# A two-layer transformer block on eight cores: the first group's weights, rounding and rotation in another order

**Trace summary.** The page is one execution under the profiler, slowest core; times in us unless marked ns, Lnnn a source line. Parts: engine busy times, 40 slices in busy tenths (PEclk is TensorE's granted clock), DMA queues, the critical chain, the costliest instruction groups (busy, mean ns, idle before and its releaser), DMA issues.

```text
span 341.4 us, 6827 instructions; the slowest of 8 cores (337.3 to 341.4 us)
## 1 busy us (share of the span) xinstructions
PE 326.4 (96%) x2189; PEld 265.5 (78%) x2189; DVE 235.6 (69%) x745; ACT 209.1 (61%) x547; POOL 166.6 (49%) x160
## 2 busy tenths in 40 slices
PE   8969999999999999999999999999999999989993
PEld 3749778796877869779687878887998867749992
DVE  2578888898888897888853125754176878634974
ACT  3266978889888897878874402573435888812430
POOL 0634147259577686837310331069855994401431
PEclk9989999999999999999999999998999999999987
DMA  7359511223102011110111100402153222000000
GB/s 181 111 164 273 182 43 37 76 60 81 59 24 62 21 34 62 31 58 18 39 58 33 33 0 0 156 0 101 40 187 121 61 67 61 2 2 0 4 0 31
DMA packets 10707, 21.96 MB, mean 64 GB/s; under 512 B 3632, under 2 KB 4272, under 8 KB 10288
## 3 DMA queue, kind: packets, MB, share of 16 engines
q1 hardware_dynamic: 10672, 21.53, 20.9%
HBM read 21.00 MB, written 0.52 MB: 63 GB/s over the span
## 4 chain that ended last, share of the span: by engine, by line
PE 76%; DVE 8%; POOL 7%; issue 6%; ACT 2%; POOLq 0%; DVEq 0%; ACTq 0%
PE bank L405 11%; PE bank L374 9%; PE bank L419 8%; PE bank L390 7%; PE bank L339 7%; PE bank L1003 6%; PE bank L1589 5%; POOL a_qk L765 3%; PE bank L362 3%; PE bank L1283 3%; PE bank L1270 3%; PE bank L136 2%; PE bank L1031 2%; PE bank L1305 2%; PE bank L1602 1%
## 5 line engine op out<-in xcount | busy, mean ns | idle before, releaser
L536 ACT ACTIVATE a_probs<-bank,a_nmax 128x256 f32<-128x256 f32 (+3 forms) x128 | 66.6, 531 | 13.3 <-DVE a_nmax L632 11.1
L632 DVE CUSTOM_DVE_ANT_0 bank<-bank,mask_rows 128x256 f32<-128x256 f32 (+3 forms) x128 | 60.6, 507 | 9.3 <-PE bank L374 8.9
L374 PE MATMUL bank<-a_k_t,a_q_t 128*128 128x256 f32 (+2 forms) x256 | 62.1, 351 | 2.4 <-ACT a_probs L536 1.2
L765 POOL TENSOR_TENSOR a_qk<-a_q_cos,a_q_sin 128x320 f32<-128x320 f32 x32 | 28.0, 876 | 48.1 <-DVE a_q_sin L624 48.1
L544 ACT COPY a_probs_t<-bank 128x512 f32<-128x512 f32 x64 | 36.6, 588 | 22.7 <-PE bank L390 21.5
L390 PE MATMUL bank<-ident,a_probs 128*128 128x128 f32 x320 | 47.5, 276 | 0.0
L374 PEld LDWEIGHTS bank<-a_k_t,a_q_t 128*128 128x128 f32 x256 | 38.6, 192 | 7.1 <-issue 4.9
L390 PEld LDWEIGHTS bank<-ident,a_probs 128*128 128x128 f32 x320 | 38.7, 142 | 4.8 <-ACT a_probs L536 1.2
L339 PE MATMUL bank<-a_w_qkv,x_t 128*128 128x384 f32 x192 | 40.0, 347 | 0.9 <-issue 0.9
L405 PE MATMUL bank<-a_probs_t,a_v 128*64 128x512 f32 (+3 forms) x256 | 38.0, 439 | 0.1
L339 PEld LDWEIGHTS bank<-a_w_qkv,x_t 128*128 128x128 f32 x192 | 32.8, 190 | 2.1 <-issue 1.1
(11 more groups left out here) (173 smaller groups left out, 632.0 us busy)
## 6 DMA issues: line engine op xcount, KB each, us to landing
a_spread<-a_by_row SPq DMA_DIRECT2D x16, 256.0 KB
a_w_raw<-in_w_qkv SPq DMA_DIRECT2D x8, 384.0 KB, 6.3
w_raw<-in_w_experts SPq DMA_DIRECT2D x5, 512.0 KB, 3.6
a_ug_raw<-in_w_ug SPq DMA_DIRECT2D x8, 256.0 KB, 8.6
a_w_out<-in_w_o SPq DMA_DIRECT2D x1, 2048.0 KB, 14.5
raw_room<-in_w_experts SPq DMA_DIRECT2D x4, 512.0 KB, 4.6
down<-in_w_dp SPq DMA_DIRECT2D x1, 1024.0 KB, 7.9
raw_room<-in_w_qk SPq DMA_DIRECT2D x1, 1024.0 KB, 6.0
```

The source lines that it names most:

```text
L374: mm = pe.matmul(s_bank[c][:, col:col + wide], q_t[:, h, t * P:(t + 1) * P], k_t[m][:, 0:wide], start=(m == 0 and (t, col) == tiles[0]), s ...
L536: e = act.activation(probs[:, h % 2, PROB_AT[t]:PROB_AT[t] + w], s_bank[c][:, col:col + w], ACT.Exp, bias=nmax[:, h % 2, t:t + 1], scale=- ...
L632: m = dve.tensor_tensor_reduce(at, at, mask_rows[:, T - (t + 1) * P:], -1.0, -MASKED, ALU.add, ALU.min, nmax[:, h % 2, t:t + 1])
L765: pool.tensor_tensor(qk[:, t, 0:QK, :].rearrange("p h d -> p (h d)"), q_cos[:, t % 2, :], q_sin[:, t % 2, :], ALU.add)
```

**Timings so far.**

| what | value |
|---|---|
| time, median of 3 runs | 342.18 us (341.8 to 342.38) |
| the profiled execution's own time | 343.26 us |
| its span on the slowest core (core 2) | 341.4 us |
| spans of cores 0 to 7 | 341.1, 340.6, 341.4, 340.3, 340.5, 339.2, 337.9, 337.3 us |
| mean granted TensorE clock of cores 0 to 7 | 0.982, 0.982, 0.978, 0.983, 0.983, 0.988, 0.996, 0.998 |
| PE busy | 326.4 us, 96% of the span |
| DVE, ACT, POOL busy | 235.6, 209.1, 166.6 us |
| chain that ended last | PE 76%, DVE 8%, POOL 7%, issue 6%, ACT 2% |

**Reference program.**

```python
# first attention: B, T, D = 4, 512, 256; HQ, HK, DH = 32, 8, 64
q = (x @ Wq).reshape(B, T, HQ, DH).transpose(0, 2, 1, 3)
kv = (x @ Wkv).reshape(B, T, 2, HK, DH)          # k = kv[:, :, 0], v = kv[:, :, 1]
k, v = repeat(k, 4), repeat(v, 4)                # four query heads share a key head
q = q * cos + rotate_half(q) * sin
k = k * cos + rotate_half(k) * sin
scores = einsum('bhqd,bhkd->bhqk', q, k) * DH ** -0.5, masked above the diagonal
out = softmax(scores) @ v                        # then out @ Wo
x = layernorm(x + attention0(x))
x = layernorm(x + ffn0(x))                       # Walsh-Hadamard transforms around two products
x = layernorm(x + attention1(x))
x = layernorm(x + moe1(x))                       # 8 experts, top 2, and a shared one
```

**Modification.** The first group's weights are issued ahead of x and rounded ahead of it; x is rounded, and its rest taken, in two halves of columns. For each of the first group's four tiles, VectorE and GpSimd first take the key and query heads 2 and 3 (`take_first`, `add_first`), and later query heads 0 and 1 (`take_late`, `add_late`), in the order of tiles 0, 3, 1, 2. The early turns go into the banks t_bank[0] and t_bank[1]; the late ones, into pv_bank, stand behind the second group's first tile of projection. In this group alone, heads 2 and 3 count as heads 0 and 1 from the turn on, and `chunk` puts their output where `w_out` wants it. The fourth tile is projected into s_bank[1] in place of s_bank[2]. The first tiles' sums of products are no longer staggered. The fillers are 13, 4 and 6 matmuls in place of 16 + 8, 6 and 5. The second group's projection waits for the rotation of the late heads of tile 0 in place of all four heads' rests, ScalarE rounds the third group's weights later, and GpSimd takes the rest of the second group's weights between the second and the third late sum. `rest_k` and `rest_q` are `rest_qk` taken apart. The diff is cut to its core.

```diff
             OUT_CHUNKS = HQ * DH // P
             EARLY = OUT_CHUNKS - 3
             AT_SLOT = [EARLY * n // TT for n in range(TT + 1)]
-            first_bank = (misc, pv_bank, t_bank[2], s_bank[2])
+            first_bank = (misc, pv_bank, t_bank[2], s_bank[1])
+            first_turn_bank = (t_bank[0], t_bank[1], pv_bank)
+            AT_TURN = (HEADS, 0, 2)
+            AT_FIRST_TURN = (HEADS, 2, 0)
+            LATE_TAKES = (0, 3, 1, 2)
+            FIRST_TAKES = 2 * TT
+
+            def taken_by(i, t):
+
+                return FIRST_TAKES + (i - 1) * TT + t + 1
+
+            def chunk(i, n):
+
+                return i * 2 + (n if i else 1 - n)
+
+            def bank_of_turn(i, n):
+                return qk_bank[n] if i else first_turn_bank[n]
+
+            def x_half(t, n):
+                return t[:, :, n * HALF:(n + 1) * HALF]
             def project_bank(i, t):
                 return misc if i else first_bank[t]
...
+                load_group(0)
                 sp.dma_start(x_raw, x_cols).then_inc(x_in, 16)
-                load_group(0)
                 sp.dma_start(rope[:], c_rope).then_inc(rope_in, 16)
                 sp.dma_start(ident[:], c_ident).then_inc(consts_in, 16)
                 sp.dma_start(mask_rows[:, T - P:], c_mask).then_inc(consts_in, 16)
...
                     if t == 0:
                         pe.wait_ge(w_split, i + 1)
-                        pe.wait_ge(q_t_ready, i * HEADS)
+                        if i == 1:
+                            pe.wait_ge(rotated, TT + 1)
+                        else:
+                            pe.wait_ge(q_t_ready, i * HEADS)
                     pe.wait_ge(v_read, i * TT + t)
-                    project_terms(i, t, TERMS).then_inc(projected, 1)
+                    project_terms(i, t, 0, len(TERMS)).then_inc(projected, 1)
                 def turn_qk(i, n):
-                    pe.wait_ge(qk_ready, i * TT + TT)
-                    at = HEADS if n == 0 else 2 * (n - 1)
+                    pe.wait_ge(qk_ready, taken_by(i, TT - 1))
+                    at = AT_TURN[n]
                     if n == 2:
                         pe.wait_ge(v_read, i * TT + TT)
-                    elif i:
+                    else:
                         pe.wait_ge(taken[n], (i - 1) * HEADS + 3)
                     for t in range(TT):
                         src = qk[:, t, at:at + 2, :].rearrange("p h r -> p (h r)")
                         mm = pe.transpose(qk_bank[n][:, t * P:(t + 1) * P], src, ident[:])
                     mm.then_inc(qk_turned[n], 1)
+
+                def turn_first(t, n):
+                    at = AT_FIRST_TURN[n]
+                    mm = pe.transpose(first_turn_bank[n][:, t * P:(t + 1) * P],
+                                      qk[:, t, at:at + 2, :].rearrange("p h r -> p (h r)"), ident[:])
+                    if t == TT - 1:
+                        mm.then_inc(qk_turned[n], 1)
...
                 pe.wait_ge(zeros_ready, 1)
-                keep_clock(pe, s_bank[0], 16)
-                pe.wait_ge(x_rounded, 1)
-                keep_clock(pe, s_bank[0], 8)
+                keep_clock(pe, s_bank[0], 13)
                 pe.wait_ge(w_rounded, 1)
-                for t in range(TT + 1):
-                    if t < TT:
-                        project_terms(0, t, TERMS[:1])
-                    if t == 1:
-                        pe.wait_ge(w_split, 1)
-                        pe.wait_ge(x_t_ready, 1)
-                    if t:
-                        project_terms(0, t - 1, TERMS[1:]).then_inc(projected, 1)
+                for t in range(TT):
+                    pe.wait_ge(x_rounded, t // 2 + 1)
+                    project_terms(0, t, 0, 1)
+                    pe.wait_ge(w_split, 1)
+                    project_terms(0, t, 1, 2)
+                    pe.wait_ge(x_t_ready, t // 2 + 1)
+                    project_terms(0, t, 2, 3).then_inc(projected, 1)
                 pe.wait_ge(consts_in, 16 * CONSTS)
-                keep_clock(pe, s_bank[0], 6)
-                pe.wait_ge(v_read, TT)
+                keep_clock(pe, s_bank[0], 4)
                 for t in range(TT):
                     pe.wait_ge(qk_ready, t + 1)
-                    for n, at in enumerate((HEADS, 0, 2)):
-                        mm = pe.transpose(qk_bank[n][:, t * P:(t + 1) * P], qk[:, t, at:at + 2, :].rearrange("p h r -> p (h r)"), ident[:])
-                        if t == TT - 1:
-                            mm.then_inc(qk_turned[n], 1)
-                keep_clock(pe, s_bank[0], 5)
-                for c in (2, 0, 1):
-                    score(0, 0, c)
+                    for n in range(2):
+                        turn_first(t, n)
+                keep_clock(pe, s_bank[0], 6)
+                score(0, 0, 2)
+                score(0, 0, 0)
+                pe.wait_ge(rotated, TT + 2)
+                pe.wait_ge(v_read, TT)
+                score(0, 0, 1)
                 for i in range(G0):
                     def beside(t):
...
                     beside(0)
+                    if i == 0:
+                        pe.wait_ge(qk_ready, FIRST_TAKES)
+                        for t in range(TT):
+                            turn_first(t, 2)
                     turn(i, 0, 0)
                     score(i, 1, 1)
...
                 def take_pv(i, n):
                     act.wait_ge(pv_done, i * 2 + n + 1)
-                    act.copy(o_t[:, i * 2 + n, :], pv_bank[:]).then_inc(pv_taken, 1)
-
+                    act.copy(o_t[:, chunk(i, n), :], pv_bank[:]).then_inc(pv_taken, 1)
+
+                round_weights(0)
                 act.wait_ge(x_in, 16)
-                act.copy(x_t[0][:], x_raw).then_inc(x_rounded, 1)
-                round_weights(0)
-
-                def take_first_values(t):
+                for n in range(2):
+                    act.copy(x_half(x_t[0], n), x_half(x_raw, n)).then_inc(x_rounded, 1)
+                for t in range(TT):
                     act.wait_ge(rotated, t + 1)
                     act.copy(v[:, 0, t, :], project_bank(0, t)[:, QK_COLS:COLS]).then_inc(v_read, 1)
-
-                for t in range(TT):
-                    take_first_values(t)
-                    if t == 1:
-                        round_weights(1)
-                for n in range(3):
-                    round_qk(0, n)
+                round_weights(1)
+                round_qk(0, 0)
+                round_qk(0, 1)
                 exp(0, 0, 2)
                 for i in range(G0):
                     exp(i, 0, 0)
-                    if i + 2 < G0:
+                    if 0 < i < G0 - 2:
                         round_weights(i + 2)
                     exp(i, 0, 1)
                     if i:
                         round_ug(i - 1)
+                    else:
+                        round_qk(0, 2)
+                        round_weights(2)
                     take_turned(i, 0, 0)
                     if i:
...
-                    cos = rope[:, 0, t:t + 1, :].to_broadcast([P, QK, DH])
-                    sin_lo = rope[:, 1, t:t + 1, 0:hd].to_broadcast([P, QK, hd])
-                    sin_hi = rope[:, 1, t:t + 1, hd:DH].to_broadcast([P, QK, hd])
-                    by_cos = q_cos[:, t % 2, :].rearrange("p (h d) -> p h d", h=QK)
-                    by_sin = q_sin[:, t % 2, :].rearrange("p (h d) -> p h d", h=QK)
+                def rotate(src, t, lo, hi, ring):
+
+                    n, hd = hi - lo, DH // 2
+                    src = src[:, lo * DH:hi * DH].rearrange("p (h d) -> p h d", h=n)
+                    cos = rope[:, 0, t:t + 1, :].to_broadcast([P, n, DH])
+                    sin_lo = rope[:, 1, t:t + 1, 0:hd].to_broadcast([P, n, hd])
+                    sin_hi = rope[:, 1, t:t + 1, hd:DH].to_broadcast([P, n, hd])
+                    by_cos = q_cos[:, ring, lo * DH:hi * DH].rearrange("p (h d) -> p h d", h=n)
+                    by_sin = q_sin[:, ring, lo * DH:hi * DH].rearrange("p (h d) -> p h d", h=n)
                     dve.tensor_tensor(by_cos, src, cos, ALU.mult)
                     dve.tensor_tensor(by_sin[:, :, 0:hd], src[:, :, hd:DH], sin_lo, ALU.mult)
-                    dve.tensor_tensor(by_sin[:, :, hd:DH], src[:, :, 0:hd], sin_hi, ALU.mult).then_inc(rotated, 1)
-                    if i:
-                        dve.tensor_copy(v[:, i % V_RING, t, :], project_bank(i, t)[:, QK_COLS:COLS]).then_inc(v_read, 1)
+                    return dve.tensor_tensor(by_sin[:, :, hd:DH], src[:, :, 0:hd], sin_hi, ALU.mult)
+
+                def take_first(t):
+                    dve.wait_ge(projected, t + 1)
+                    after(dve, qk_ready, t - 1)
+                    rotate(first_bank[t], t, 2, QK, t % 2).then_inc(rotated, 1)
+
+                def take_late(n):
+
+                    dve.wait_ge(v_read, LATE_TAKES[n] + 1)
+                    dve.wait_ge(qk_ready, TT + n - 1)
+                    rotate(first_bank[LATE_TAKES[n]], LATE_TAKES[n], 0, 2, n % 2).then_inc(rotated, 1)
+
+                def take_qk(i, t):
+
```

(133 more changed lines are left out.)

**Estimate beforehand.** The prediction took a chain of short steps to bind the first 24 us, and TensorE from then on. Gains of 2.0 and 0.4 us made 2.4, so 342.18 became about 339.7 us, range 337.6 to 341.7.

**Effect.** Slower: a run takes 4.2% more time than it did.

| | before | after |
|---|---|---|
| time, median of 6 runs each | 342.0 us (341.58 to 342.41) | 356.68 us (355.97 to 358.73) |
| ratio, 95% interval | | 1.042 (1.0394 to 1.0446) |
| the profiled execution's own time | 343.26 us | 356.05 us |
| its span, slowest core | 341.4 us (core 2) | 354.2 us (core 7) |
| its span, fastest core | 337.3 us (core 7) | 336.3 us (core 2) |

The account below looks back on a forecast made before the run.

Parts of the forecast that it names:

- the start is a chain of short steps: First 24 us: short steps across engines bind, not one engine; a shift of the start reaches the end almost whole.
- First rotation: VectorE's first rotation in the start, 10.84 us before, put at 9.3 us with weights first and x in halves.
- first score: End of the start's chain: first score moves from 19.04 to about 17.0 us, 2.0 us gained.
- the second group's sums would lose their wait for the split of two queries: Second group's first sum, at 23.41 us: wait of at most 0.9 us goes, late work takes back about half; gain 0.4.
- 2.4 us would come out at the end: Whole kernel: the gains of 2.0 and 0.4 us sum to 2.4 us, from 342.18 to about 339.7 us.
- the dip to 1.2 GHz at 24 us: TensorE's clock, 24 to 28 us: costs up to 1.6 us; a denser start may lose it, other gaps may deepen it.
- the fewer fillers and the wait ahead of the first sums: Strongest way to slower: second stretch at 1.2 GHz, with late second-group work, gives back 4 us: 343.5; chance of slower 0.09.

**Why the prediction was wrong.**

The main cause of the measured outcome: TensorE falls to 0.81 of full clock on one or more pairs of neighbouring cores, 4 to 5 us behind the first sums, and stays there for about 160 us. Such a pair is called slowed here. Spans of such cores were 353.8 to 357.0 us, those of the others of the same executions 335.8 to 339.5 us; in 100 us a slowed core completes 596 matmuls for 673. What sets it off is the new start: put into the old kernel alone it took 358.1 us for 342.5, and the rest of the change alone took 341.1.

Step by step:

- That the start is a chain of short steps and that its shortening would reach the first scores: right. First rotation forecast at 9.3 us, measured 9.24; first score forecast near 17.0, measured 16.53 (19.04 before), so 2.5 us for the 2.0, on core 2.
- That the second group's sums would lose their wait for the split of two queries, 0.4 us net: right in kind, too small. They begin at 19.78 us for 23.41, 3.6 us earlier against the 2.4 of the sum.
- That 2.4 us would come out at the end: the size came out once the clock was kept, but in part by luck. With six fillers (matmuls on zeros) more ahead of the sums and nothing else changed the kernel took 339.7 and 339.8 us on two chips, 2.7 and 2.3 us under the kernel before beside it. How much of this is the shorter chain differs by core: the first product with the values began at 37.84 us on core 2 before, at 35.44 on core 7, which had no dip and an earlier first sum, and at 34.39 on core 2 after. Against the best core of before the lead is 1.0 us. The rest is that the late cores are late less often: five of the eight cores before had the dip to 1.2 GHz at 24 us, up to 1.6 us each, and with the six fillers the clock was 1.00 from 24 to 28 us on all eight. The forecast named this dip but had it in no term of its 2.4 us.
- The step that failed: the fewer fillers and the wait ahead of the first sums were priced as at worst one more short stretch at 1.2 GHz, together with late work on the second group 4 us given back, 343.5 us (339.7 and 4 are 343.7). That stretch came, on cores 1 and 4, whose 24 first sums took 5.91 and 5.79 us for 4.41; it cost them 1.4 to 1.5 us and didn't decide the time. What decided it was a level of which the forecast didn't speak: 0.81, on other cores, for 160 us, about 18 us. The range, 337.6 to 341.7, had no room for it.

The profile before held the sign. Its core 2, at 230 us, in the middle of dense matmuls, by its windows:

```profile
229.00:230.00 1.00, 1.00 (x5) 1.00 0.00 0
230.00:231.00 1.00, 1.00 (x5) 0.86 0.00 0
231.00:240.00 9.00, 8.99 (x35) 0.81 0.33 117
```

TensorE was busy for the whole microsecond ahead of this fall, so it isn't the loss of clock behind idle time, against which fillers are written. Core 3 fell with core 2, within the same microsecond, and cores 4 and 5 stood at 0.81 from about 324 us. The mean clocks of 0.978 to 0.983 on five cores were taken for the dip at 24 us alone, which by itself is 1.6 us of 341, a mean clock of 0.995. The Trainium skill, in "TensorE: Matmul & The Clock Gate", part 1, in its caution on the peak-current limiter, states a third state of 13/16 (0.8125) of the full clock that comes 5 to 20 us after a third core of a die begins dense matmuls, takes the whole die, and holds while the load lasts. By that rule the old start, whose eight cores all run the same 24 sums, should have fallen too. The traces agree on the level (0.81); for the new start the delay was 4.0 to 5.2 us from a core's own first sum, at the short end of that. They differ on the rest: a pair of cores falls and the other pair of its die need not (cores 4 and 5 at 0.991 beside 6 and 7 at 0.911), and it is released at 173 us with TensorE busy for 4.85 of the next 5 us. One execution of the change did have a whole die at 0.81 to 0.82, for the whole of it (379.1 us). That page of the Trainium skill also says that operands of zeros don't trip it, which fits with zeros between or ahead of the sums being harmless here; no run measured a current.

What in the start does it is shown in part. Three things coincide: a wait of TensorE ahead of the first sums, sums that follow each other without a break, and the split of x beside them. With six fillers in the wait the loss went (0 of 8 executions; on one of the two chips the unaltered change beside it had a slowed pair in 5 of 6 and a slow die in the sixth), and this is shown. With 0.25 us of zeros between the tiles (0 of 7), or with the sums held back until x was split (0 of 6), it went too, but these two ran on a chip on which the unaltered change wasn't run, so they are evidence and not proof. Idle time alone didn't bring it: the kernel before without its eight later fillers, with waits of up to 2.6 us ahead of its staggered sums, took 342.5 us, as with them. So no one of the three is enough by itself. That their loads add up to something that passes a limit by little would fit this, but no run measured a load or a limit.

The kept traces of the change (two) and of the new start in the old kernel add one thing. They hold twelve pairs. In six of them one core was at 1.2 GHz in its first sums, and none of these was slowed; in the other six both cores ran the sums at full clock, and four were slowed. Full clock on both isn't enough either: in the trace with 17 fillers ahead of the sums all four pairs had it, and none was slowed. How closely the two cores of a pair are aligned doesn't decide it alone: slowed pairs began their first sums 0.04 to 0.32 us apart, and with x split ahead of the sums all four pairs began within 0.16 us and none was slowed. Not separated is which of halved x, order of transfers and unstaggered sums counts for most. The transfers beside the sums weren't tried by themselves.

**What to carry to other kernels.**

Matmuls on zeros ahead of a dense block can be worth more than the short stretch at 1.2 GHz against which they are written: six of them made 16.5 us here, because with them the 160 us at 0.81 didn't come. If a transfer's landing decides when the block begins, tie the last few to that landing (here two behind x's arrival, 0.6 us, with first sums at 7.7 to 8.9 us for 7.7 to 9.0 without them on the same chip) and not to a count: one filler took 0.43 us at first and about half of that some microseconds later, so 17 of them left up to 1.7 us open. Before trusting a gain of 1% at a kernel's start, look at each core's clock: here a mean near 0.91 on two neighbours cost 17.9 us, and the dip to 1.2 GHz cost 1.6.

**What the runs showed of the hardware that was not expected.**

- In the kept traces the level 0.81 comes to pairs of cores, both within the same microsecond. On core 6 the clock fell at 12.8 us (0.96 over 12 to 13 us in the kernel with the new start alone), 4.6 us behind its first sum at 8.19; over the eight slowed cores of three traces it was 4.0 to 5.2 us.
- Set off near 12 us it lasted about 160 us; set off at 230 us in the kernel before, about 13 us. The cores that were slowed from the start have nearly the same mean clock, 0.904 to 0.915, in all six executions of the change.
- At 0.81 a core loses less than the clock says: 11.4% of its matmuls per 100 us, for a clock lower by 19%. In the execution with a whole die at 0.81 to 0.82 throughout, its four cores took 376.5 to 377.2 us and the other four 337.5 to 338.4, so the slow ones took 11.5% more.
